# Decoder kernel: scores issued two steps ahead of the transposes, and the copy of the transposes placed ahead of the maxima

### What does this kernel compute?

```python
def attention(q, k, v):          # q: 128 x 128, k and v: 120 or 128 keys x 128, split in 16 heads of 8
    scores = einsum('bhqd,bhkd->bhqk', q, k) * scale
    attn = softmax(scores, axis=-1)
    return einsum('bhqk,bhkd->bhqd', attn, v) @ Wo + bo

x = layernorm(x + mamba(x))
x = layernorm(x + attention_x0(x, ctx))
x = layernorm(x + experts(x))
x = layernorm(x + attention_s1(x) + x)   # with its own residual
x = layernorm(x + attention_x1(x, ctx))
x = layernorm(x + ffn_quantized(x))
```

### What does the change do?

On TensorE the prologue issues the scores of steps 0 and 1 in place of step 0 alone, and step k then issues the scores of k+2 (before: k+1) and, behind them and the slot, the transposes of k. The number of score banks (NS = 2) and all semaphore waits are as before. On VectorE the copy of the transposes of k-1 stands ahead of the maxima of k+1 and of the residual's statistics; before, it stood behind both. The function that gives the slot of a step now returns a list, with the same slots at the same steps.

```diff
--- before.py
+++ after.py
@@ -294,14 +294,10 @@
         def end_of(chain):
             return STEPS * len(chain) + TURN_X - QUADS
 
-        def slot_at(k, kind):
-
-
-            if kind in (BODY, NO_PRE):
-                for i, at_k in CHAIN_SLOTS.items():
-                    if at_k == k:
-                        return i
-            return None
+        def slots_at(k, kind):
+
+
+            return [i for i, at_k in CHAIN_SLOTS.items() if kind in (BODY, NO_PRE) and at_k == k]
 
         def early_slots(k, kind):
 
@@ -642,7 +638,7 @@
                 project(0, -1)
                 if kind != FIRST:
                     turn_pair(2, g, 1)
-                for k in range(NS - 1):
+                for k in range(NS):
                     scores(k)
                 for k in range(last_step(kind) + 1):
                     i = due(k, TURN_R, chain)
@@ -657,10 +653,9 @@
                     i = to_project(k, chain)
                     if i is not None:
                         project(i, k)
-                    if k + NS - 1 < steps:
-                        scores(k + NS - 1)
-                    i = slot_at(k, kind)
-                    if i is not None:
+                    if k + NS < steps:
+                        scores(k + NS)
+                    for i in slots_at(k, kind):
                         slot(g + 1, i)
                     for i in early_slots(k, kind):
                         if kind == FIRST:
@@ -1266,20 +1260,19 @@
                     done = due(k, ADD, chain)
                     if done is not None:
                         residual(done)
+                    if 0 < k <= steps:
+                        copy_prob_T(k - 1)
+                    if done is not None:
+                        residual_stats(done)
                     if k + 1 < steps:
                         maxima(k + 1)
-                    if done is not None:
-                        residual_stats(done)
-                    if 0 < k <= steps:
-                        copy_prob_T(k - 1)
                     if done is not None:
                         variance(done)
                     sums_and_norm(due(k, RECIP, chain), due(k, NORM, chain))
                     i = due(k, SCALE, chain)
                     if i is not None:
                         scale_o(i)
-                    i = slot_at(k, kind)
-                    if i is not None:
+                    for i in slots_at(k, kind):
                         slot(g + 1, i)
                     for i in early_slots(k, kind):
                         slot(1 if kind == FIRST else g + 2, i)
@@ -1431,8 +1424,7 @@
                     i = to_project(k, chain)
                     if i is not None:
                         mask(i, 0)
-                    n = slot_at(k, kind)
-                    if n is not None:
+                    for n in slots_at(k, kind):
                         slot(g + 1, n)
                     for n in early_slots(k, kind):
                         slot(1 if kind == FIRST else g + 2, n)
```

### Where does the old version spend its time?

One profiled execution on the slowest core, in us unless ns is written; L12 is line 12 of the kernel. 1 busy time (PEld: TensorE's weight loads), 2 busy tenths in 40 slices (PEclk: granted clock), 3 DMA queues, 4 the chain that ended last, 5 costly groups with the idle time before them and its releaser, 6 DMA issues.

```text
span 1291.8 us, 15619 instructions
## 1 busy us (share of the span) xinstructions
PE 923.0 (71%) x4480; PEld 490.1 (38%) x4480; DVE 737.6 (57%) x1670; ACT 528.8 (41%) x2170; POOL 377.1 (29%) x270
## 2 busy tenths in 40 slices
PE   5766668788667766788767766878766776776664
PEld 1223334444433433434433333534433334533332
DVE  2982379976443457977453448987453334723343
ACT  4322453364454442345435443335444342244342
POOL 2653115553211203654211112745221110331210
PEclk9897989899996777989898587979976675877596
DMA  5430002210001002210001001221000000000000
GB/s 200 130 99 0 35 17 98 87 44 2 5 1 34 1 9 92 82 58 17 1 5 34 1 1 54 85 68 39 1 5 1 1 1 9 1 1 1 1 1 9
DMA packets 21383, 42.86 MB, mean 33 GB/s; under 512 B 2544, under 2 KB 2928, under 8 KB 21168
## 3 DMA queue, kind: packets, MB, share of 16 engines
q1 hardware_dynamic: 21296, 41.83, 10.1%
HBM read 40.64 MB, written 1.18 MB: 32 GB/s over the span
## 4 chain that ended last, share of the span: by engine, by line
PE 54%; DVE 25%; issue 15%; POOL 2%; ACT 2%; DMA 1%; DVEq 1%; POOLq 0%; SPq 0%; ACTq 0%
PE ps L586 15%; PE ps L597 10%; DVE prob_T L1208 9%; PE ps L610 5%; DVE ps L1127 3%; DVE h L1135 3%; PE ps L401 2%; POOL hc L1415 2%; PE ps L695 2%; PE ps L551 2%; PE ps L626 2%; PE ps L548 2%; DVE res_main L1342 1%; PE ps L522 1%; PE ps L477 1%
## 5 line engine op out<-in xcount | busy, mean ns | idle before, releaser
L1200 DVE TENSOR_REDUCE n_max<-ps 128x4 f32<-128x480 f32 (+1 forms) x192 | 128.3, 668 | 457.9 <-PE ps L586 457.9
L905 ACT ACTIVATE prob<-ps,n_max 128x120 f32<-128x120 f32 (+1 forms) x768 | 268.7, 363 | 281.2 <-DVE n_max L1200 281.1
L1426 POOL TENSOR_TENSOR k_exp<-k_T,const_w 128x960 f32<-128x960 f32 (+1 forms) x92 | 168.2, 1843 | 510.8 <-ACT k_T L878 278.5
L597 PE MATMUL ps<-const_w,prob 128*120 128x128 f32 (+1 forms) x768 | 141.5, 315 | 245.8 <-DVE prob_T L1208 235.1
L597 PEld LDWEIGHTS ps<-const_w,prob 128*120 128x120 f32 (+1 forms) x768 | 94.2, 157 | 419.6 <-issue 401.5
L1415 POOL TENSOR_TENSOR hc<-h,c_s 128x512 f32<-128x512 f32 x128 | 162.5, 1270 | 282.8 <-DVE h L1135 282.8
L586 PE MATMUL ps<-k_exp,q_T 128*128 128x480 f32 (+1 forms) x384 | 238.7, 709 | 6.9 <-DVE k_exp L1194 4.4
L905 ACT ACTIVATION_READ_ACCUMULATOR prob<-ps,n_max 128x1 f32 x768 | 156.6, 204 | 0.0
L1135 DVE TENSOR_TENSOR_SCAN h<-d_a,ps 128x512 f32<-128x512 f32 x128 | 155.4, 1214 | 2.0
L477 PE MATMUL ps<-hc,const_w 128*128 128x512 f32 x256 | 141.9, 640 | 0.3 <-POOL hc L1415 0.3
L1208 DVE COPY prob_T<-ps 120x512 f32<-120x512 f32 (+1 forms) x192 | 130.4, 679 | 2.0 <-PE ps L597 2.0
(11 more groups left out here) (149 smaller groups left out, 1087.1 us busy)
## 6 DMA issues: line engine op xcount, KB each, us to landing
c_s<-c_rows SPq DMA_DIRECT2D x128, 256.0 KB, 3.2
rest_w<-rest_w_dram SPq DMA_DIRECT2D x1, 2888.0 KB, 11.6
x_pad<-x_pad_dram SPq DMA_DIRECT2D x4, 262.0 KB, 3.2
x<-x_tok_dram SPq DMA_DIRECT2D x4, 256.0 KB, 3.2
out_dram<-x SPq DMA_DIRECT2D x4, 256.0 KB, 2.7
mamba_w<-mamba_w_dram SPq DMA_DIRECT2D x1, 818.0 KB, 4.6
u<-conv_rep_dram SPq DMA_DIRECT2D x1, 512.0 KB, 5.4
ctx_T<-ctx_T_dram SPq DMA_DIRECT2D x4, 120.0 KB, 2.5
```

Source lines behind the costliest of these rows:

```text
L597: mm = nc.tensor.transpose(tiles(PT)[0:keys, h_, :], prob[k % NP][:, h_, 0:keys], ident)
L905: ex = nc.scalar.activation(prob[k % NP][:, h_, 0:keys], S[k % NS][:, h_ * keys:(h_ + 1) * keys], ACT.Exp, bias=n_max[k % NP][:, h_:h_ + 1 ...
L1200: nc.vector.tensor_reduce(n_max[k % NP][:, :], sc, AX.X, ALU.max, negate=True).then_inc(at[a, "m"], 1)
L1426: nc.gpsimd.tensor_tensor(*masked_k(s, half, 2, ATTN[a]["keys"]), ALU.mult).then_inc(at[a, "km"], 1)
```

### What were the times without the change?

| | |
|---|---|
| median of 3 runs | 1303.45 us (1289.81 to 1308.15) |
| profiled execution | 1293.55 us, span 1291.8 us, granted TensorE clock 0.835 |
| TensorE matmuls busy | 923.0 us (71%) |
| TensorE weight loads busy | 490.1 us (38%), overlapping the matmuls |
| VectorE busy | 737.6 us (57%) |
| ScalarE busy | 528.8 us (41%) |
| GpSimd busy | 377.1 us (29%) |
| chain that ended last | PE 54%, DVE 25%, issue 15% |

### What happened to the run time?

Run time went down by 18.9%.

The kernel after takes 1052.71 us (median of 4 runs, 1047.67 to 1062.89) against 1300.9 us before (with one more run than the 1303.45 us shown above); the ratio is 0.811, 95% interval 0.802 to 0.820. In the profiled executions the span went from 1291.8 to 1046.4 us, 245.4 us less.

A forecast was written before the change was run, and what follows sets the result against it. The prediction took one serial TensorE-VectorE round trip per attention step as the bound. Gains of 140 us (steps without a slot) and 15 us (steps with one), less 20 us for clock, took 135 us off 1303: 1168 us, range 1105 to 1240.

The forecast's parts named there:

- the loop that the prediction named: Each attention step: scores, maxima, copy and transposes run serially between TensorE and VectorE, with a 1.44 us stall before the transposes.
- Stalls of TensorE in the steps without a scan slot: About 141 of 192 steps: the 1.44 us stall before the transposes goes, 0.3 us wait remains; counted 1.0 us each, 140 us.
- Steps with a slot: 51 steps where VectorE alone needs 3.25 us and the step already takes 3.3 to 4.2: 0.3 us each, 15 us.
- The new loop through the exponentials: With two score banks, 2.5 us a step, below TensorE's work in most steps; TensorE bounds, remaining wait 0.3 us a step.
- The forecast's way to a slow end (1320 us): Scores wait for exponentials; a late ScalarE moves the stall to the scores, ending near 1320 us; chance of slower 0.03.
- The clock: A denser TensorE may get a lower granted clock than the present 0.835; 20 us subtracted from the gain.

### Why the time fell further than the prediction said

The kernel took 1052.7 us where 1168 us were forecast. The main cause of the gain is the loop that the prediction named, and what the prediction had wrong is the clock. Before, VectorE was told to take the maxima of the newly issued scores before it copied the previous transposes, and TensorE could not start the next transposes without that copy. So scores, maxima, copy and transposes stood one behind the other in every step, and TensorE stood still 235.1 us in total ahead of the transposes for the copy. After the change it is 5.7 us. Each half of the change breaks this loop by itself: with the copy moved ahead of the maxima alone the kernel took 1057.9 us, with the scores issued a step earlier alone 1026.4 us, with both 1052.7 us, against 1297 to 1301 us before.

The 192 attention steps run in five chains. Into 51 steps a slot is woven, a piece of the selective scan (Mamba) of a later group. The terms of the forecast, one by one:

- Stalls of TensorE in the steps without a scan slot. The prediction said 1.44 us of stall should go and 0.3 us of new wait should come, and counted 1.0 us net in some 141 steps, 140 us. Measured over 139 of them, between the copies of successive steps: TensorE's idle time fell from 206.3 to 70.2 us, 136.1 us or 0.98 us a step. Right, with some luck in the number: 1.44 less 0.3 is 1.14, not 1.0, while the mean stall over all steps was 1.29 us (235.1 us in 182 waits) and not the 1.44 us of the one step shown. The two slips cancel.
- Steps with a slot. The prediction said 0.3 us each, 15 us in all. Measured over 48 of them: 183.1 to 165.9 us, 0.36 us each, with idle time down from 46.9 to 25.6 us. The size is right, the reason only in part. The prediction put a scan of 1.21 us on VectorE into all 51 steps; only 33 of them have one. The 30 measured steps with a scan went from 117.8 to 113.3 us, 0.15 us each, and the 18 without one from 65.4 to 52.6 us, 0.71 us each. That the two average to the forecast is luck.
- The new loop through the exponentials. The prediction said that it would be shorter than TensorE's own work in most steps and leave about 0.3 us a step. TensorE waits 57.4 us for exponentials ahead of the scores, 0.3 us over 192 steps. Right in size. Where TensorE had little other work the loop did bind: in the last chain TensorE was busy 2.0 us a step (63.66 us in 32 steps), under the 2.7 to 3.5 us that the prediction counted on, and a step took 2.5 us. The forecast's way to a slow end (1320 us), a late ScalarE that stalls the scores, is seen in small: these waits come to 11 to 13 us in each of the five chains, and are densest in the first, where 16 steps hold 11.3 us and the longest of all (3.37 us). That chain gained only 3 us of 70, but by way of the clock: its idle time fell by 9.5 us, and a clock of 0.86 instead of 0.98 took 6.5 us back.
- The clock. This is the step that failed. The prediction subtracted 20 us, on the idea that a denser TensorE might be granted a lower clock, with no row behind it. The mean granted clock went from 0.835 up to 0.901 instead, and the same 4480 matmuls took 86.4 us less. The term was wrong in sign and in size: minus 20 us forecast, plus 86 us measured. The forecast of 135 us was 155 us of stalls less 20; the measured 245 us are 159 us of idle time and 86 us of busy time. That the 86 us are the clock, and not less work, is shown by the time that TensorE was busy at the lower of its two levels (1.2 GHz of 2.4 GHz): it fell from 328.1 to 152.9 us, and half of the difference is 87.6 us.

That filling the stalls raises the clock, at least in the last chain, was shown without the change: in the kernel before, one 1.02 us matmul on constants was put into the stall in each of the 32 steps of the last chain. The granted clock of that chain went from 0.76 to 1.00 and the chain took 109 us instead of 130, with the stall's cause left in place. Without the filler, the same chain under the full change also ran at 1.00. And each half of the change alone, which takes most of the stalls away, brought the busy time at the lower clock down too, from 328.1 us to 197.6 us (copy moved) and 171.7 us (scores early).

The warning was in the trace of before: its score matmuls have a median of 592 ns but a mean of 709 ns, and 97 of the 384 ran wholly at the lower level (their mean is 1048 ns, that of those at the upper level 584 ns), and in the last chain the clock was 0.76 though TensorE was busy only 66% of the time. A high load did not hold it down: more load, the filler, raised it. The page "TensorE: Matmul & The Clock Gate" of the Trainium skill says in its section "What's actually happening" that the default state is throttled, and activity releases the throttle. By that rule closing the stalls raises the clock, and the trace agrees for the three long chains (0.88, 0.86 and 0.79 to 0.95, 0.97 and 0.95) and the last (0.76 to 1.00). The first chain went the other way, from 0.98 to 0.86. Three times its clock fell (at 135.4, 152.5 and 159.3 us) just behind or in waits for exponentials of 3.37, 2.81 and 2.35 us, while before the change no stall of the last chain at 0.76 was over 1.67 us; which of the waits turned the clock down was not tested. So the stalls of a chain in total do not tell its clock: before, the first and the last chain were both busy for about 66%, at 0.98 and at 0.76, and why they differ stays open.

What stays open: how much the full change would have given with the clock held as before. Only the last chain was tested for the clock alone; for the rest the 86 us are read from the trace, by busy time at either clock level (328.1 us busy at the lower level before, 152.9 after).

### What carries over to other kernels?

Where two engines hand work back and forth over several buffers, write down for each wait what stands ahead of its producer in that engine's program: a loop that runs through an unrelated instruction (here the maxima in front of the copy) can be cut by moving one call, here on either side, and moving both may take something back (here 1052.7 us with both, 1026.4 us with the better half). When a stall of TensorE goes, read the granted clock of the stage too: if matmuls of the same shape stand at two durations there (here 1.08 and 0.62 us for four transposes), the stall can cost twice, once by itself and once by making the work beside it slower. Estimate that term from the busy time at the lower clock in that stage.

### What did the runs show of the hardware?

- Extra work made the kernel faster. 42 filler matmuls in the stalls of the kernel before, 43.8 us of TensorE time, took 26 us off the whole time (1297.4 to 1271.4 us). TensorE's granted clock was 1.00 instead of 0.76 in the last chain, and its busy time at the lower clock fell from 328.1 to 266.1 us over the whole kernel.
- The granted clock did not follow TensorE's busy share of a chain alone: after the change the first chain is busy 79% at a clock of 0.86; before, it was busy 66% at 0.98, and the last chain 66% at 0.76.
- ScalarE's and VectorE's pieces had the same durations at either level of TensorE's clock. In the kernel before, 144 copies at the upper level and 40 at the lower take 679 and 680 ns in the mean, the exponentials 363 and 361 ns, the maxima 669 and 668 ns, where the transposes on TensorE take 279 and 426 ns and the score matmuls 584 and 1048 ns.
